# Last three stages of a two-layer language-model tower put into one block, with their weights loaded and folded earlier

### What is the reference?

```python
def _L0_ffn_ref(x, Wr, br, W1, b1, g1, be1, m1, v1, W2, b2, g2, be2, m2, v2, Wo, bo):
    feat = jnp.mean(x, axis=0)                      # over the 64 sequences
    w = jax.nn.softmax(feat @ Wr + br, axis=-1)     # one gate for each position
    h = jax.nn.relu(_bn(jnp.einsum('bfd,edh->bfeh', x, W1) + b1, g1, be1, m1, v1))
    h = jax.nn.relu(_bn(jnp.einsum('bfeh,ehk->bfek', h, W2) + b2, g2, be2, m2, v2))
    y = jnp.einsum('bfeh,ehd->bfed', h, Wo) + bo
    return jnp.einsum('bfed,fe->bfd', y, w)
...
def _L1_attn_ref(x, qkv_w, qkv_b, proj_w, proj_b, rpb_table):
    attn = jnp.einsum('bnhd,bmhd->bhnm', q * scale, k)   # windows of 64, 8 heads of 8
    bias = jnp.transpose(rpb_table[rel_idx], (2, 0, 1))
    attn = jax.nn.softmax(attn + bias[None], axis=-1)
    out = jnp.einsum('bhnm,bmhd->bnhd', attn, v).reshape(Bw, Nw, Cd)
    return out @ proj_w + proj_b
...
def _L1_ffn_ref(x, gamma, beta, Wr, br, W1, b1, W2, b2):
    xn = (x - mu) * jax.lax.rsqrt(var + EPS) * gamma + beta
    logits = jnp.einsum('bsd,de->bse', xn, Wr) + br
    top_vals, top_idx = jax.lax.top_k(logits, K)         # 2 of 8 experts
```

### Which lines change?

The weights of both feed-forwards are loaded at the end of the tower's load queue. What is worked out from them (`turned`, `columns`, `powers`, `scales`, `products`, `folded`) is called between the pipeline-filling steps of `attention0`. The second attention's bias table is fetched without a wait in the weight block; its reversal ends `folded`, and its transposes and splits (`turn_bias`, `bias_turned`, `bias_parts`, `bias_stacks`) run in `ffn0`. `ffn0_gate`, `ffn0`, `attention1` and `ffn1` become sets of streams, which `last_three` puts into one block on shared feed-forward buffers and shared PSUM banks. The first steps of `attention1` are called within the last blocks of `ffn0`, the first steps of `ffn1` near the end of `attention1`. In place of the barriers stand waits on the stores and reads of the stage before. The diff is shown without changes of indentation, cut to its core.

```diff
+def in_turn(order, stages, count):
     most = max(ahead for _, _, ahead in order)
     least = min(ahead for _, _, ahead in order)
     for k in range(-most, count - least):
+        turn = [(name, u, k + ahead) for name, u, ahead in order if 0 <= k + ahead < count]
+        for i, (name, u, n) in enumerate(turn):
+            stages[name](n if u is None else 2 * n + u)
+            yield k, i == len(turn) - 1
...
 # chunk_tower, sync
                 load(xi[:, :, :], a["x"].rearrange("s l -> (s l)").rearrange("(g n c) -> n g c", n=P, c=C))
+                later.loads(sp)
...
 # attention_weights
                 for n in range(HEADS):
-                    sp.dma_start(hank1[:, n, :], bass.AP(...)).then_inc(sem("bT"), 16)
+                    sp.dma_start(given.hank[:, n, :], bass.AP(...)).then_inc(given.sem("hank"), 16)
-                dve.wait_ge(sem("bT"), 16 * HEADS)
-                step(nc.vector.tensor_copy(A1.biasS[:, :, :], hank1[:, :, ::-1]))
-                dve.sem_inc(sem("biasS"), 1)
-                for c in range(2):
-                    dve.wait_ge(sem("bS"), c + 1)
-                    step(nc.vector.tensor_copy(A1.biasT[...], ps[c][:, :]))
...
 # attention0
-                in_order(ORDER0["POOL"], {...}, NPR)
+                in_order(ORDER0["POOL"], {...}, NPR, {2: lambda: later.powers(pool)})
-                in_order(ORDER0["DVE"], stages, NPR)
+                in_order(ORDER0["DVE"], stages, NPR, {2: lambda: later.columns(dve, tchunk), 3: lambda: later.scales(dve),
+                                                   4: lambda: later.folded(dve, tchunk)})
 # weights, PE
                         n = Z * p + z
+                        if n == 0:
+                            pe.wait_ge(later.sem("folded"), 2)
-                in_order(ORDER0["PE"], stages, NPR)
+                in_order(ORDER0["PE"], stages, NPR, {0: lambda: later.turned(pe, tchunk), 1: lambda: later.products(pe, tchunk)})
...
 # ffn0, sync
+            if b == NBLK - 1:
+                advance(ahead, 5)
             sp.wait_ge(sem("hout"), b + 1)
...
 # ffn0, gpsimd
+        gate.corr_kept(pool)
         for b in range(NBLK):
             keep(b)
             if b + 2 < NBLK:
                 norm(b + 2)
+            if b < 3:
+                att.ones(pool, b)
+            if b == NBLK - 3:
+                advance(ahead, 2)
+            if b == NBLK - 2:
+                advance(ahead, 1)
...
 # ffn0, vector
             moments(b)
+            if b == 0:
+                att.bias_turned(dve)
+                gate.vector(dve)
...
+                if p == 3 and 1 <= b <= 4:
+                    att.pads(dve, b - 1)
+                if p == 3 and b == 5:
+                    att.bias_parts(dve)
+                if p == 3 and b == 6:
+                    att.bias_stacks(dve)
+                if p == 1 and b == NBLK - 2:
+                    advance(ahead, 2)
+                if p == 1 and b == NBLK - 1:
+                    advance(ahead, 1)
+                if p == 2 and b == NBLK - 1:
+                    advance(ahead, 2)
...
 # ffn0, scalar and tensor
+                if b == NBLK - 1:
+                    advance(ahead, (1, 1, 2, 1)[p])
...
+        att.turn_bias(pe)
         turn(0)
+        gate.tensor(pe)
         first(0, 0)
...
+                if b == NBLK - 1:
+                    advance(ahead, 1)
         third(NBLK - 1, NPAIR - 1)
+        advance(ahead, 1)
         tail(NBLK - 1)
...
+def last_three(nc, K, A1, F, G, W, slots, h1, h2, h3, h_out):
...
+        def pair_stored(eng, p):
+            b = p // 2
+            eng.wait_ge(s0(f"stored{b % 2}"), 16 * (b // 2 + 1))
...
+            def _(sp):
+                steps = att.sync(sp)
+                f0.sync(sp, steps)
+                drain(steps, {33: lambda: f1.early_loads(sp)})
+                f1.sync(sp)
...
+            def _(dve):
+                steps, last = att.vector(dve), f1.vector(dve)
+                f0.vector(dve, att, steps)
+                drain(steps, {33: next(last)})
+                for _ in last:
+                    pass
...
+            def _(pe):
+                steps, last = att.tensor(pe), f1.tensor(pe)
+                f0.tensor(pe, att, steps)
+                drain(steps, {34: next(last), 35: next(last)})
+                for _ in last:
+                    pass
...
 # build
-        ffn0_gate(nc, a, K, F)
-        ffn0(nc, K, F, h1, h2)
-        attention1(nc, K, A1, slots, h2, h3)
-        ffn1(nc, a, K, h3, out.rearrange("s l e -> (s l) e"))
+        last_three(nc, K, A1, F, G, W, slots, h1, h2, h3, out.rearrange("s l e -> (s l) e"))
```

More of the change, by code:

```diff
@@ L611, in in_order, with advance, drain @@
     for k in range(-most, count - least):
-        for name, u, ahead in order:
-            if 0 <= k + ahead < count:
-                stages[name](k + ahead if u is None else 2 * (k + ahead) + u)
+        turn = [(name, u, k + ahead) for name, u, ahead in order if 0 <= k + ahead < count]
+        for i, (name, u, n) in enumerate(turn):
+            stages[name](n if u is None else 2 * n + u)
+            yield k, i == len(turn) - 1
+def advance(steps, n):
+    for _ in range(n):
+        next(steps)
+def drain(steps, beside=None):
+    beside = dict(beside or {})
+    for k, last in steps:
+        if last and k in beside:
+            beside.pop(k)()
+    assert not beside, beside
+def in_order(order, stages, count, beside=None):
+    drain(in_turn(order, stages, count), beside)
 ORDER1 = {
@@ new lines, in one, with sb @@
+    def one(n, shape, dt=F32):
+        return ctx.enter_context(nc.sbuf_tensor("a1_" + n, shape, dt))
+    def sb(n, k, shape, dt=F32):
+        return [one(f"{n}{u}", shape, dt) for u in range(k)]
+    hin = sb("hin", 4, [P, T, V])
+    stat, mv, rstd = sb("stat", 2, [P, T, 6]), sb("mv", 2, [P, T, 2]), sb("rstd", 2, [P, 2, T])
+    xn, xT = sb("xn", 2, [P, T, V]), sb("xT", 2, [P, 2, P])
+    parts, rest = sb("parts", 2, [P, 3, NTP], BF16), sb("rest", 2, [P, NTP])
+    qst, kst = sb("qst", 3, [P, NA, NTP], BF16), sb("kst", 3, [P, NA, NTP], BF16)
@@ new lines, in attention1 @@
+    va = sb("va", 4, [P, T, HEADS, VW])
+    mx, m2 = sb("mx", 2, [P, Q, 2, NA]), sb("m2", 2, [P, Q, 2, 2, NA], BF16)
+    mT = sb("mT", 2, [2 * HEADS, NU], BF16)
+    pr = sb("pr", 2, [P, 4, NA, NU])
+    oT, rs = sb("oT", 2, [P, 2, NU]), sb("rs", 2, [P, Q, HEADS])
+    on, onT = sb("on", 2, [P, Q, V]), sb("onT", 2, [P, P])
+    hres, hout = sb("hres", 3, [P, T, V]), sb("hout", 4, [P, Q, V])
+    bias3 = one("bias3", [P, 3, HEADS, P], BF16)
+    biasT, brest = (pr[1][:, s, :, :].rearrange("p h n -> p (h n)").rearrange("p (h m) -> p h m", m=P) for s in range(2))
@@ new lines, in attention1, with toks, banks @@
+    pair3, low3, twice = one("pair3", [P, HEADS, P], BF16), one("low3", [P, 2, 2, P], BF16), one("twice", [P, 64], BF16)
+    chunk, tchunk, fb, ob = ps.wide[0:2], ps.wide[2], ps.front, ps.back
+    hi_v = h_in.rearrange("(b t p) e -> b p t e", p=P, t=T)
+    ho_v = h_out.rearrange("(g t p) e -> g p t e", p=P, t=Q)
+    half = [slice(64 * q, 64 * q + 64) for q in range(2)]
+    def toks(g):
+        return slice((g % 2) * NU, (g % 2) * NU + NU)
+    def banks(c):
+        return c[:, :, :].rearrange("p b n -> p (b n)")
@@ new lines, in sync, with spread, stage, fetch @@
+    def sync(sp):
+        def spread(r):
+            def stage(p):
+                sp.wait_ge(sem(("part0", "mid", "low")[r]), p + 1)
+                if r == 0 and p >= 2:
+                    sp.wait_ge(sem(f"stack{(p - 2) % 3}"), 64 * ((p - 2) // 3 + 1))
+                for qk in range(2):
+                    at = [n for n, pair in enumerate(SPREAD) if pair[qk] == r]
+                    step = at[1] - at[0] if len(at) > 1 else 1
+                    sp.dma_start(slots[p % 2, qk, at[0]:at[-1] + 1:step, :, :].rearrange("n r t -> r n t"),
+                                 parts[p % 2][64 * qk:64 * qk + 64, r, :].unsqueeze(1)
+                                 .broadcast_to([64, len(at), NTP])).then_inc(sem(f"slots{p % 2}"), 16)
+            return stage
+        def fetch(qk):
+            dst = (qst, kst)[qk]
+            def stage(p):
+                sp.wait_ge(sem(f"slots{p % 2}"), 96 * (p // 2 + 1))
+                if p < 3:
+                    sp.wait_ge(sem("ones"), 3)
+                else:
+                    sp.wait_ge(sem("t_ps"), 8 * (p - 2))
+                for q in range(2):
+                    sp.dma_start(dst[p % 3][64 * q:64 * q + QR, :, :],
+                                 slots[p % 2, qk, :, 32 * q:32 * q + 32, :]
+                                 .rearrange("n (d a) t -> n d (a t)", a=NA)).then_inc(sem(f"stack{p % 3}"), 16)
+            return stage
+        def store(g):
+            sp.wait_ge(sem("hout"), g + 1)
+            sp.dma_start(ho_v[g], hout[g % 4][:, :, :]).then_inc(sem(f"stored{g % 4}"), 16)
+        return in_turn(ORDER1["SP"], {"spread0": spread(0), "spread1": spread(1), "spread2": spread(2),
```

(129 more changed lines are left out.)

2138 lines of the change are left out of this document (1011 added, 1127 removed).

### Where does the old version spend its time?

How to read it: one execution, slowest core, us unless ns; L and a number is a source line. 1 busy time by engine, 2 the same in 40 slices (tenths; PEclk the granted TensorE clock), 3 DMA queues, 4 the chain that set the end, 5 groups by cost and what they waited for, 6 DMA issues and landing times. The chain is left out here.

```text
span 2119.6 us, 47057 instructions
## 1 busy us (share of the span) xinstructions
PE 1669.1 (79%) x18662; PEld 829.6 (39%) x18662; DVE 1419.9 (67%) x3471; ACT 932.1 (44%) x1331; POOL 776.1 (37%) x1017
## 2 busy tenths in 40 slices
PE   0766696577887762999938999999989659999998
PEld 0523364355554431344413444444444322222222
DVE  1444568477878752466559999999998336666664
ACT  0034310244444430455505776777767414444443
POOL 0022214467777650433333333344432012222221
PEclk9877798599999985899957999999999859999999
DMA  1000001455555521111123343434433100001000
GB/s 40 1 0 0 0 20 63 123 156 158 164 156 166 149 66 34 26 41 41 26 76 90 111 113 105 114 111 112 114 99 93 34 10 21 21 20 30 21 16 15
DMA packets 166633, 146.15 MB, mean 69 GB/s; under 512 B 92127, under 2 KB 145554, under 8 KB 166418
## 3 DMA queue, kind: packets, MB, share of 16 engines
q1 hardware_dynamic: 157202, 133.69, 22.5%
q0 software_dynamic: 9216, 9.50, 1.6%
HBM read 70.72 MB, written 71.31 MB: 67 GB/s over the span
## 5 line engine op out<-in xcount | busy, mean ns | idle before, releaser
L829 DVE TENSOR_REDUCE a_mx<-a_s 128x4 f32<-128x1024 f32 x256 | 309.6, 1219 | 10.1 <-PE a_s L997 5.6
L931 ACT ACTIVATE a_pr<-a_t 128x1024 f32<-128x1024 f32 x256 | 261.9, 1023 | 106.1 <-PE a_t L1044 66.0
L2411 DVE TENSOR_TENSOR f_act<-f_act,f_pg 128x1024 f32<-128x1024 f32 x128 | 156.1, 1219 | 129.8 <-ACT f_act L2466 105.0
L2466 ACT ACTIVATE f_act<-f_ph,f_b 128x1024 f32<-128x1024 f32 x128 | 139.4, 1115 | 63.9 <-PE f_ph L2531 63.8
L2055 DVE SCALAR_TENSOR_TENSOR f_g<-f_pl,f_nt,f_gate 128x512 f32<-128x512 f32 x128 | 90.2, 747 | 90.4 <-PE f_pl L2143 90.4
L765 POOL TENSOR_TENSOR a_parts<-a_rest,a_parts 128x512 bf16<-128x512 f32 x32 | 36.9, 1152 | 309.0 <-ACT a_parts L907 309.0
L2531 PE MATMUL f_ph<-f_xT,f_w 64*128 64x512 f32 x512 | 148.3, 656 | 0.0
L1062 PE MATMUL a_o<-a_pr,a_va 128*32 128x256 f32 x2048 | 141.6, 395 | 6.0 <-DVE a_hout L862 6.0
L2556 PE MATMUL f_py<-f_act,f_w 128*64 128x512 f32 x512 | 139.0, 621 | 0.4 <-DVE f_act L2411 0.4
L997 PE MATMUL a_s<-a_kst,a_qst 48*128 48x256 bf16 x1024 | 103.4, 283 | 39.1 <-DMA a_qst<-slots 24.5
L2095 ACT ACTIVATE f_h<-f_pl,f_t,f_s 128x512 f32<-128x512 f32 x128 | 92.6, 773 | 75.5 <-PE f_pl L2131 75.5
(11 more groups left out here) (419 smaller groups left out, 3641.2 us busy)
## 6 DMA issues: line engine op xcount, KB each, us to landing
slots<-a_parts SPq DMA_DIRECT2D x128, 192.0 KB
a_kst<-slots SPq DMA_DIRECT2D x128, 192.0 KB
a_qst<-slots SPq DMA_DIRECT2D x128, 192.0 KB
slots<-a_parts SPq DMA_DIRECT2D x128, 128.0 KB
slots<-a_parts SPq DMA_DIRECT2D x128, 64.0 KB
f_hin<-h_attn SPq DMA_DIRECT2D x32, 256.0 KB, 3.2
h_tower<-lg SPq DMA_DIRECT2D x16, 256.0 KB, 2.0
a_hin<-h_tower POOLq DMA_DIRECT2D x32, 128.0 KB, 5.4
```

Of the source, the lines that this page charges most:

```text
L829: nc.vector.tensor_reduce(mx[g % 2][:, t, :, 2 * c:2 * c + 2], f, AX.X, ALU.max) \
L931: nc.scalar.activation(pr[g % 2][:, s, :, :].rearrange("p h n -> p (h n)"), banks(tchunk), ACT.Exp).then_inc(sem("p"), 1)
L2411: nc.vector.tensor_tensor(act2[e % 2][:, :, :], act1[e % 2][:, :, :], pg[:, :, :], ALU.mult) \
L2466: nc.scalar.activation(act1[e % 2][:, :, :].rearrange("p q n -> p (q n)"), ph[e % 2][:, :, :].rearrange("p q n -> p (q n)"), ACT.Gelu, bia ...
```

### How fast was the old version?

| | before |
|---|---|
| median of 3 runs | 2118.96 us |
| lowest to highest | 2116.41 to 2120.04 us |
| the profiled execution's time, and its span | 2121.99 us, 2119.6 us |
| busy PE / DVE / ACT / POOL | 1669.1 / 1419.9 / 932.1 / 776.1 us |
| mean granted clock of PE | 0.904 of full speed |

### Faster or slower?

Run time went down by 2.4%.

The changed kernel takes 2067.44 us (median), where the kernel before took 2117.68 us beside it: ratio 0.976, 95% interval 0.974 to 0.978. That is about 50 us less, with 88 us forecast and the range ending at 2060 us. One of its four runs, at 2540.21 us with a mean granted clock of 0.59, was in a slow state: the ratio leaves it out, and the median of the other three is 2066.25 us. The profiled execution took 2065.77 us, its span is 2063.5 us.

A forecast was written before the change was run, and what follows sets the result against it. Stages were taken as held by PE (feed-forwards) or DVE (second attention), with nearly every engine idle at the seams. Terms -6 - 30 - 32 + 6 - 33 + 6 + 1 = -88 us gave 2031 us, range 2008 to 2060.

The forecast's parts named there:

- the first attention's last instruction to the first expert matmul: Gate seam, 59 us before: a barrier, first norm and gate chain stay, first matmul some 29 us after; 30 us less.
- the first feed-forward's last sum to the second pair's split: Seam of 34 us before the second attention: done within the last feed-forward blocks instead; 32 us less.
- the second attention's last output to the first router step of the second feed-forward: Seam of 34 us before the second feed-forward: nearly all removed; 33 us less.
- The bias table's wait at the start: Weight block: DVE's 7.5 us wait and the transposes behind it go, issue of transfers stays; about 6 us less.
- memsets: Early memsets: 1 us more.
- The strongest way to a slower kernel: First feed-forward staying at TensorE's lower clock: about 180 us more, ending near 2210 us; chance of slower 0.03.
- the folding of the weights in the first attention: First attention's filling: some 12 us of DVE work in small steps, PE waiting between; 6 us more.
- the second attention's first steps squeezed into the first feed-forward's last blocks: First feed-forward's last blocks: DVE and PE work squeezed between PE-bound blocks; 6 us come back.

### Why was the prediction wrong: the seams closed, the neighbours paid?

The forecast was 2031 us with a range up to 2060 us; the kernel took 2067 us. The direction was right and the gain too large: 50 us measured, 88 us forecast.

**Right: what the seams were worth.** The forecast took 30 us out of the way from the first attention's last instruction to the first expert matmul, 32 us out of the way from the first feed-forward's last sum to the second pair's split, and 33 us out of the way from the second attention's last output to the first router step of the second feed-forward. The traces show 27.9 us (59.1 to 31.2), 33.1 us (33.7 to 0.6) and 33.6 us (33.8 to 0.2). The bias table's wait at the start was put at 6 us less, with 1 us back for memsets; the way to the first attention became 9.1 us shorter.

**Right: the clock does not turn the change around.** The strongest way to a slower kernel was a feed-forward at TensorE's lower clock level. In the traces of both kernels its steady block takes 12.94 us, at a granted clock of 1.00. The clock did fall for some microseconds behind single waits, as told below.

**Wrong: what the moved work costs where it was put.** This is the main cause of the smaller gain: the stages that took in moved work grew by 46.5 us, where the forecast had 12. It set 6 us for the folding of the weights in the first attention, 6 us for the second attention's first steps squeezed into the first feed-forward's last blocks, and nothing for the bias table's split within that stage or for the early start of the second feed-forward within the second attention. These terms were too small: the three stages grew by 12.2, 19.2 and 15.1 us (the last by 7.6 us in a second trace of the same kernel). What the forecast left out is what stands behind moved work. In these traces each engine ran its instructions in the kernel's order, so a moved step that must wait, or a long one, held up the stage's own next step on that engine, and through it the other engines. Four places show it:

- VectorE splits the bias table inside the first feed-forward in two lumps. VectorE had been busy 60% there (121 of 202 us in the kernel before), so by its idle time the work would have fitted. But the first lump delayed one pair's own step, PE waited 3.72 us for it, the sixteen matmuls behind the wait took 2.01 us instead of 1.04 at a lower granted clock, and the two blocks took 18.3 and 17.7 us instead of 12.94. With the same work in eight pieces they took 12.9 and 13.7 us: 9.4 us came from the lumping, not from the work.
- In the last feed-forward block ACT stood 3.7 us, twice, at a step of the attention that PE reaches only after its own work on the block, and the feed-forward's activation stood behind it. The last two sums came 9.4 us late. With those steps one pair (a quarter of a block) later, 5.7 us of that went.
- In the second attention's last turns PE stood 6.3 us for the next stage's normalised block, ahead of its own ready work, and the next stage's first loads went out right behind the last fetch of queries, for which PE then waited 2.96 us instead of 0.37. The gaps between outputs there were 16.3 and 14.7 us (8.8 and 9.2 before). In five traces with these turns as they were, PE waited 1.3 to 3.0 us for the queries, and the second gap was 11.6 to 14.7 us. With the loads one turn later and the statistics one turn earlier both gaps were 8.9 us or less, and the last eight gaps together 9.3 us shorter (4.9 us against the second trace of the changed kernel). The forecast had no term for this. This alteration has a price of its own: the second feed-forward then took 405.3 us instead of 401.6 to 402.7.
- In the first attention the folding stood ahead of the first split of queries and keys on VectorE, which it delayed by 8 us; the transfers of queries and keys hang from the split. With the folding behind the split the stage took 7.6 us less. What was left, 5.3 us over the same stage in the kernel before, is near the 6 us that the forecast had set for it.

With all four places altered at once the kernel took 2033.25 us beside 2059.75 us for the changed kernel: 26.5 us less, and 0.9606 of the kernel before, where the forecast was 0.959. The stages were then 17.5 us longer than before the change, where the changed kernel's were 47.6 us longer and the forecast had 12. The fall of 80 us is near the forecast's 88, so most of the missing gain was in these four places. That the figure is so near has some chance in it: the terms at the seams and at the start were off by up to 4 us, in both directions. What stays open: some 4 us in the first feed-forward's last block, and why the second feed-forward's first block runs at a lower clock once its loads and statistics are moved.

### What carries over to other kernels?

When stages with a barrier between them are put into one block, count two things: what the seam costs, by the timeline from the last useful instruction to the first, and for each moved step what stands behind it in its engine's order while it waits. Idle share does not say whether moved work is free. On an engine that was busy 60% of the stage, the same work cost about 10 us in two lumps and about 1 us in eight pieces, and in the first attention the folding cost 7.6 us less once it stood behind the step that the other engines wait for. So cut moved work into short pieces, and put them behind such steps. Here it also paid to start the next stage's loads after the last transfer that the running stage needs, and its first compute so early that its result was ready when PE reached the step that uses it; but look at the next stage too, which became about 3 us longer with it.

### What did the runs show of the hardware?

Two operations of the bias table's split, when it ran in one go (a lump) in the first feed-forward, were longer on VectorE while GpSimd worked beside them: the subtraction from SBUF to SBUF took 1.95 us, and 1.21 us as one of eight separate pieces; the cast took 1.65 us, and 0.70 us in the kernel before. GpSimd's rows in the changed kernel for this stretch:

```profile
910.00 1.60 POOL L2078 TENSOR_TENSOR f_xn<-f_xn,f_rstd 128x512 f32<-128x512 f32 x1
911.57 2.25 POOL L2085 TENSOR_TENSOR f_hres<-f_hin,f_corr 128x512 f32<-128x512 f32 x1
```

They took 1.04 and 1.27 us in the blocks without a lump. The four operations ended one after the other: GpSimd's first at 911.60 us, the subtraction at 912.69, GpSimd's second at 913.82 and the cast at 914.37, as if each had waited for the one ahead of it. The Trainium skill, page "SBUF — State Buffer", section "SBUF: two separate sides", says that VectorE and GpSimd have one port pair in common, held by one of them for a whole instruction, and that a VectorE operation with two inputs in SBUF counts against a GpSimd operation that reads SBUF. The trace agrees, with 1.95 for 1.21 us (VectorE) and 2.25 for 1.27 us (GpSimd). So the lump lasted 5.6 us, from 910.03 to 915.63, where the sum of its operations alone is 3.8 us (0.68, 1.21, 0.70 and 1.23).

Behind the waits PE's granted clock was lower. Over the last 34 us of the second attention, where PE stood 6.3 us, it was 0.80 against 0.93 before the change and 0.95 with the loads and statistics moved. So part of the growth there is PE's own work at the lower level: the same sixteen matmuls of the weighted values took 1.94 us right after the wait of 2.96 us for the late fetch of queries, and 1.07 us ahead of it.
